# Two reorderings in one in-order slot: the softmax maximum after the window product on VectorE, the softmax exponent behind other short work on ScalarE

## The chip, the cores and the metric

The program runs on one core of a Trainium2 chip. The metric is the device time of the whole program in microseconds, the median of three runs. The engines are named TensorE (PE in the rows; PEld is its weight load), VectorE (DVE), ScalarE (ACT), GpSimd (POOL) and SyncE (SP).

## The reference, cut to what matters

The program runs two layers over 16 images of 128 channels and 56 x 56 pixels. Layer 0 is an attention block over 49 windows of 8 x 8 pixels, each of which attends to four chosen windows, with a depthwise 5 x 5 convolution of V (called lepe) added, and an MLP:

```
att = jnp.einsum('bpqhd,bpkhd->bphqk', q_pix * SCALE, k_sel)
att = jax.nn.softmax(att, axis=-1)
o = jnp.einsum('bphqk,bpkhd->bpqhd', att, v_sel)
...
o = (o + lepe) @ wo_w + wo_b
xh = xh + o
z = gelu(_ln(xh, ln2_g, ln2_b) @ mlp_w1 + mlp_b1, approximate=False) @ mlp_w2 + mlp_b2
```

Layer 1 is a modulated deformable 3 x 3 convolution with 8 groups of 16 channels. Each of the 72 (group, tap) samples of a pixel is a bilinear sample at a learned offset:

```
val = corner(y0i, x0i, ...) + corner(y0i, x0i + 1, ...) + corner(y0i + 1, x0i, ...) + corner(y0i + 1, x0i + 1, ...)
val = val * mask
return einsum("bgckhw,ogck->bohw", val, wr) + b_dcn
```

## The kernel before

**Two images at once.** After a setup, the program runs 17 rounds of a function `body(xi, di)`: layer 0 of image `xi` and layer 1 of image `di = xi - 1`. The first round has no `di`, the last no `xi`, so 15 rounds have both. Each engine has its own `body`, and all of them are written over the same grid of slots: 28 tiles `t` of two image rows, and 9 slots `q` in each, so n = 9 t + q runs from 0 to 251. An engine executes its queue in the written order, and semaphores tie the queues together.

**Layer 1 in a slot.** TensorE's `windows` (L1043) makes 32 small matmuls: column weights ("hats") times map rows, into one of two banks. VectorE's `weigh` (L1608) multiplies the bank by the row weights into `prod`. GpSimd's `add_rows` sums `prod` into samples. In the slots q = 5 to 8 and 0 TensorE's `turn_samples` (L1017) transposes samples of an earlier tile into the spare part of the same bank, and ScalarE's `copy_samples` (L1307) copies them out after `weigh` of that slot. In those slots `weigh` waits for `turn_samples`, in the others for `windows` alone. TensorE's `windows` of slot n waits for `weigh` of slot n - 2 and for the `copy_samples` that read its bank. ScalarE computes the hats of three slots ahead (L1260 Abs and L1264 Relu). Short per-tile steps lie at fixed q: offsets (TensorE L1000, VectorE L1593 at q = 1), `outside` at q = 1, `copy_columns` (L1269) and `row_sizes`, `row_hats` (L1295, L1300) at q = 2, `masks` (L1284) at q = 3, and `relu` (L1313) at q = 6, which waits for the second half of `deform` (L1057), which TensorE does in that slot.

**Attention in a slot.** Window w starts at slot n0 = 59 + 3 w. TensorE computes the scores (L917) in slot n0, VectorE their maximum (`maxes`, L1531) in n0 + 1, ScalarE the exponent (`exps`, L1209, two instructions) in n0 + 1, TensorE transposes it (`turn`, L926) at the end of its slot n0 + 2, ScalarE copies that (L1216) in n0 + 3, TensorE multiplies by V (`pv`, L941) in n0 + 4, and VectorE divides (`scale_heads`, L1536 and L1538) in n0 + 5. The residues are fixed: `maxes` and `exps` fall on q = 0, 3, 6; `turn` and `scale_heads` on q = 1, 4, 7; scores on q = 2, 5, 8. TensorE's scores of window w wait, before they write their bank, for `scale_heads` of window w - 2, which is in the slot just before. The scores come in TensorE's slot right behind `windows` and `turn_samples`; `turn` comes near its end.

**The rest of layer 0.** Seven bands of eight image rows follow each other 21 slots apart, from slot 83 on (band b at 83 + 21 b). Before its start VectorE runs 25 lepe taps (L1552, each with a drain ahead of it, L1551) over 12 slots, two or three in a slot, at the end of the slot. Then ten `post` steps follow, one per slot: `ol` (L1560), the product with wo (L954), layer norm, three MLP matmuls (L967) with their copies `hid` (L1231), the Gelu over all three (L1234, with a table load before and after) in step 7, and the second MLP matmul (L971) in step 8. Step 7 of bands 0 to 5 falls into slots 90, 111, 132, 153, 174, 195, which are all slots of `exps`; in band 6 it is slot 216, behind the last `exps`.

**VectorE's order in a slot** is: offsets, `scale_heads`, `maxes`, `weigh`, flags, then `x_slot` (lepe, post and the rest). **ScalarE's** is: `column_distances` (L1260), `exps`, outside, `copy_columns`, `row_sizes`, the first mask, `relu`, `row_hats`, `x_slot` (copy of the transposed exponent, qkv, post), `copy_samples`, further masks, `column_hats` (L1264).

Of the kernel before, what the change touches and what calls it, by code (L numbers as in the profile page):

```python
# [28 lines left out]
NT = H // 2  # L29
# [7 lines left out]
Q = CPG * 3  # L37
# [19 lines left out]
VT, NP = Q + 5, 5  # L57
# [97 lines left out]
def build(nc, a, out):  # L155
# [9 lines left out]
    with ExitStack() as ctx:  # L165
# [3 lines left out]
        def sem(name):  # L169
            return ctx.enter_context(nc.semaphore(name))  # L170
# [178 lines left out]
        s_vt = sem("samples_turned")  # L349
# [20 lines left out]
        def cnt(i, each, n):  # L370

            return i * each + n if isinstance(i, int) else i[0] * each + (i[1] * each + n)

        def wait(eng, s, n):

            if not (isinstance(n, int) and n <= 0):
                eng.wait_ge(s, n)
# [10 lines left out]
        def tile_of(di, xi, t):  # L388

            return (di, t) if t < NT else (xi, t - NT)  # L390

        def before(di, t, k):

            if di is None or t >= k:
                return di, t - k
            return (None, None) if isinstance(di, int) and di == 0 else (after(di, -1), t - k + NT)

        def pair_of(di, t, q):

            for k in (1, 2):  # L400
                p = k * Q + q - VT
                if 0 <= p < NP:
                    return before(di, t, k) + (p,)
            return None, None, None

        def bank_of(w):
            return (bs, bs2)[w % 2]
# [10 lines left out]
        def qkv_step(n):  # L418
            m = n - Q0
            if 0 <= m < NB * QS and m % QS in STEP:  # L420
                return m // QS, STEP.index(m % QS)
            return None, None

        def post_step(n):
            m = n - P0
            if 0 <= m < NB * BSL and m % BSL <= 9:
                return m // BSL, m % BSL
            return None, None

        def step_of(n, lag):  # L430

            m = n - A0 - lag
            return m // SWIN if 0 <= m < SWIN * P2 and m % SWIN == 0 else None
# [698 lines left out]
        def _(act):  # L1132
# [66 lines left out]
            def v_last(i, b):  # L1199
                bank = (bp, bs)[(7 * b + 6) % 2]  # L1200
                act.wait_ge(s_u, cnt(i, 2 * 49, 2 * (7 * b + 7)))
                act.activation(vb[:, 4:NWIN, :], bank[0:64, 0:3 * C].rearrange("p (w c) -> p w c", c=C),
                               ACT.Copy).then_inc(s_v, 1)

            def exps(i, w):
                act.wait_ge(s_mx, cnt(i, P2, w + 1))
                wait(act, s_tr, cnt(i, P2, w))
                for h in range(2):
                    ex = act.activation(pr[:, h, :], bank_of(w)[:, h * 256:(h + 1) * 256], ACT.Exp,  # L1209
                                        bias=nmx[w % 2][:, h:h + 1])  # L1210
                ex.then_inc(s_ex, 1)

            def copy_turned(i, w):
                act.wait_ge(s_tr, cnt(i, P2, w + 1))
                wait(act, s_pv, cnt(i, HEADS * P2, HEADS * w))
                act.activation(pt[:].rearrange("p h m q -> p (h m q)"), bank_of(w)[:], ACT.Copy).then_inc(s_pt, 1)  # L1216
# [98 lines left out]
            def x_slot(i, n):  # L1315
                w = step_of(n, 3)
                if w is not None:
                    copy_turned(i, w)
                b, k = qkv_step(n)
                if k is not None:  # L1320
                    qkv(i, b, k)
                if n == Q0 + NB * QS:
                    v_last(i, NB - 1)
                b, k = post_step(n)
                if k is not None:
                    post(i, b, k)
                if n == G0 + 1:
                    gate(i)
                b, k = offset_step(n)
                if k is not None:  # L1330
                    offset_features(i, b, k)

            def body(xi, di):
                for t in range(NT):
                    ni, nt = tile_of(di, xi, t + 1)
                    fi, ft = tile_of(di, xi, t + 2)
                    pi, pt_ = before(di, t, 2)
                    for q in range(Q):
                        hi, hg = group_of(di, xi, t * NG + q // CPG + 1)
                        if hi is not None:  # L1340
                            column_distances(hi, hg, q % CPG)
                        w = step_of(t * Q + q, 1) if xi is not None else None
                        if w is not None:
                            exps(xi, w)
                        if fi is not None and q == PXT - 1:
                            outside(fi, ft)
                        if fi is not None and q == PXT:
                            copy_columns(fi, ft)
                        if ni is not None and q == WYH:
                            row_sizes(ni, nt)  # L1350
                        if fi is not None and q == PXT + 1:
                            masks(fi, ft, 0)
                        if pi is not None and q == WD + 1:
                            relu(pi, pt_)
                        if ni is not None and q == WYH:
                            row_hats(ni, nt)
                        if fi is not None and q == PXT - 1:
                            outside_sum(fi, ft)
                        if xi is not None:
                            x_slot(xi, t * Q + q)  # L1360
                        bi, bt, p = pair_of(di, t, q) if di is not None else (None, None, None)
                        if bi is not None:

                            act.wait_ge(s_wm, cnt(di, NT * Q, t * Q + q + 1))
                            copy_samples(bi, bt, p, hb[(t * Q + q) % 2])
                        if fi is not None and q in (PXT + 1, PXT + 2):
                            masks(fi, ft, q - PXT)
                        if hi is not None:
                            column_hats(hi, hg, q % CPG)
# [13 lines left out]
        def _(dve):  # L1383
# [206 lines left out]
            def offsets(i, t):  # L1590
                dve.wait_ge(s_om, cnt(i, NT, t + 1))
                wait(dve, s_vok, cnt(i, NT, t - 3))
                dve.tensor_tensor(pxy[t % 4][:], bm[:, 0:3 * S], padd[:], ALU.add).then_inc(s_pxy, 1)  # L1593
# [5 lines left out]
            def weigh(i, t, q):  # L1599
                if q % CPG == 0:  # L1600
                    wait(dve, s_val, cnt(i, NG * NT, NG * t + q // CPG - 1))
                if q == 0:
                    dve.wait_ge(s_wy, cnt(i, NT, t + 1))
                dve.wait_ge(s_win, cnt(i, 2 * Q * NT, 2 * (t * Q + q + 1)))
                x = hb[(t * Q + q) % 2][:, :, 0:CP * WR * CG].rearrange("p a (m c) -> p a m c", c=CG)
                w = wy[t % 2][:, q * NS:(q + 1) * NS, :].rearrange("p (a j) r -> p a (j r)", a=2)
                o = prod[(t * NG + q // CPG) % 2][:, (q % CPG) * NS:(q % CPG + 1) * NS].rearrange("p (a j) r c -> p a (j r) c", a=2)
                dve.tensor_tensor(o, x, w.unsqueeze(3).to_broadcast([128, 2, CP * WR, CG]), ALU.mult).then_inc(s_wm, 1)  # L1608
# [27 lines left out]
            def body(xi, di):  # L1636
                for t in range(NT):
                    fi, ft = tile_of(di, xi, t + 2)
                    for q in range(Q):
                        n = t * Q + q  # L1640
                        if fi is not None and q == OM + 1:
                            offsets(fi, ft)
                        if xi is not None:
                            w = step_of(n, 5)
                            if w is not None:
                                scale_heads(xi, w)
                            w = step_of(n, 1)
                            if w is not None:
                                maxes(xi, w)
                        if di is not None:  # L1650
                            bi, bt, p = pair_of(di, t, q)
                            if bi is not None:
                                dve.wait_ge(s_vt, cnt(bi, NP * NT, NP * bt + p + 1))
                            weigh(di, t, q)
                        if fi is not None and q == PXT + 2:
                            flags(fi, ft)
                        if xi is not None:
                            x_slot(xi, n)
# [44 lines left out]
```

## Time and profile before

| | |
|---|---|
| median of three runs | 12782.23 us (12779.39 to 12808.23) |
| the profiled execution | 12808.23 us, its span 12806.4 us |
| mean granted TensorE clock | 0.918 |
| busy: TensorE, its weight load | 82%, 62% |
| busy: ScalarE, VectorE, GpSimd | 71%, 61%, 53% |

The span runs from the first to the last instruction; device time is 1.8 us longer. The profiled execution is the slowest of the three runs, 26 us (0.2%) above the median.

### The profile page before, as it was taken

The numbers are of one execution on the slowest core, as the hardware profiler recorded it, in microseconds if no ns is written. First come the engines' busy times: TensorE is split into PE (matmuls) and PEld (weight loads), VectorE is DVE, ScalarE is ACT, GpSimd is POOL, SyncE is SP. The second block draws the span as 40 slices with busy tenths as digits, with TensorE's granted clock in tenths as the row PEclk, the third lists the DMA queues.
The fourth block names the chain that finished last, engine by engine and source line by source line (L and its number), as shares of the span: only waits on it lengthen the run. The fifth ranks groups of instructions, "written<-read, shape, count | busy, mean of one in ns | idle before, by whom it ended". The sixth has DMA issues, their size and how long they took to land.

```text
span 12806.4 us, 500910 instructions
## 1 busy us (share of the span) xinstructions
PE 10472.2 (82%) x187900; PEld 7905.2 (62%) x187900; DVE 7819.6 (61%) x11602; ACT 9063.1 (71%) x19604; POOL 6817.9 (53%) x6194
## 2 busy tenths in 40 slices
PE   3678888888888888888888888888888888841888
PEld 2346666666666666666666666666666666631677
DVE  6456666575665667576665756666575756621754
ACT  1357777777777777777777777777777777731788
POOL 0025555656455555655555564655556565566577
PEclk7789999999999999999999999999999999975998
DMA  4235455545545554554555545555555455421454
GB/s 132 58 89 124 122 126 126 124 124 123 126 122 125 125 124 122 125 127 122 125 124 126 124 122 124 123 125 125 125 123 125 123 124 125 122 65 32 121 134 122
DMA packets 1846524, 1512.65 MB, mean 118 GB/s; under 512 B 1006688, under 2 KB 1381984, under 8 KB 1841568
## 3 DMA queue, kind: packets, MB, share of 16 engines
q1 hardware_dynamic: 1834468, 1474.31, 46.7%
q8 instruction: 1549, 25.38, 0.9%
q14 instruction: 1291, 10.58, 0.3%
q0 software_dynamic: 9216, 2.38, 0.2%
HBM read 1297.68 MB, written 178.25 MB: 115 GB/s over the span
## 4 chain that ended last, share of the span: by engine, by line
PE 44%; DVE 12%; issue 11%; ACT 10%; DVEq 8%; SPq 4%; POOL 3%; POOLq 3%; DMA 2%; ACTq 1%
PE windows L1043 10%; PE bank_small L1000 7%; PE bank_small L1057 5%; DVE bank_post L1552 5%; DVEq L1551 5%; PE windows L1017 4%; PE bank_post L971 3%; DVE prod L1608 3%; PE bank_scores L917 3%; ACT hats L1260 2%; POOL gbuf L772 2%; DVEq L1537 2%; PE bank_scores L926 2%; ACT hats L1264 2%; PE bank_post L967 2%
## 5 line engine op out<-in xcount | busy, mean ns | idle before, releaser
L1608 DVE TENSOR_TENSOR prod<-windows,wy 128x640 f32<-128x640 f32 x4032 | 3294.7, 820 | 2995.6 <-PE windows L1017 2240.6
L695 POOL TENSOR_TENSOR prod<-prod 128x768 f32<-128x768 f32 x1344 | 2468.7, 1837 | 4061.8 <-DVE prod L1608 4059.6
L1043 PEld LDWEIGHTS windows<-fx,hats 64*64 64x64 f32 x129024 | 2651.8, 138 | 1417.4 <-issue 1314.0
L1043 PE MATMUL windows<-fx,hats 64*64 64x80 f32 x129024 | 3312.9, 242 | 190.0 <-issue 61.9
L1260 ACT ACTIVATE hats<-hats,cst 128x512 f32<-128x512 f32 x4032 | 2875.3, 713 | 341.7 <-DMA hats<-sample_columns 287.6
L1264 ACT ACTIVATE hats<-hats 128x512 f32<-128x512 f32 x4032 | 2509.0, 622 | 0.5
L1552 DVE SCALAR_TENSOR_TENSOR bank_post<-xpad,lepw,bank_post 128x448 f32<-128x448 f32 x2688 | 1851.9, 689 | 222.2 <-issue 1.3
L1000 PE MATMUL bank_small<-wom,ofp 128*128 128x216 f32 x8064 | 1751.1, 354 | 65.2 <-ACT rt L1313 64.3
L697 POOL TENSOR_TENSOR prod<-prod 128x384 f32<-128x384 f32 x1344 | 1479.3, 1101 | 197.2 <-issue 7.9
L700 POOL TENSOR_TENSOR val<-prod 128x384 f32<-128x384 f32 x1344 | 1439.9, 1071 | 269.0 <-issue 229.2
L1000 PEld LDWEIGHTS bank_small<-wom,ofp 128*128 128x128 f32 x8064 | 1433.4, 194 | 121.6 <-issue 83.1
L1307 ACT ACTIVATE valt<-windows 128x256 f32<-128x256 f32 (+1 forms) x2240 | 807.2, 360 | 913.3 <-DVE prod L1608 894.5
L1017 PE MATMUL windows<-cst,val 128*128 128x128 f32 x4032 | 968.6, 314 | 428.1 <-POOLq L790 424.6
L1057 PE MATMUL bank_small<-valt,wdcn 128*128 128x128 f32 x8064 | 1150.5, 291 | 17.4 <-issue 12.2
L1057 PEld LDWEIGHTS bank_small<-valt,wdcn 128*128 128x128 f32 x8064 | 1077.3, 206 | 64.2 <-issue 23.9
L917 PE MATMUL bank_scores<-ksel,qbd 128*128 128x256 f32 x3136 | 903.6, 414 | 166.5 <-DVE ob L1538 72.8
L1209 ACT ACTIVATE pr<-bank_scores,nmx 128x256 f32<-128x256 f32 x1568 | 654.9, 469 | 385.8 <-DVE nmx L1531 385.7
L1017 PEld LDWEIGHTS windows<-cst,val 128*128 128x128 f32 x4032 | 435.3, 145 | 651.7 <-POOLq L790 422.0
L1502 DVE SCALAR_TENSOR_TENSOR xw<-xpad,posw,xw 128x896 f32<-128x896 f32 (+1 forms) x395 | 727.4, 1841 | 36.1
L917 PEld LDWEIGHTS bank_scores<-ksel,qbd 128*128 128x128 f32 x3136 | 578.9, 206 | 266.0 <-issue 193.1
L926 PE MATMUL bank_scores<-cst,pr 128*128 128x128 f32 x3136 | 530.1, 295 | 253.7 <-ACT pr L1209 253.7
L676 POOL TENSOR_SCALAR pxy<-pxy 128x72 f32<-128x72 f32 x448 | 181.5, 405 | 1016.3 <-DVE pxy L1593 859.9
(196 smaller groups left out, 12334.6 us busy)
## 6 DMA issues: line engine op xcount, KB each, us to landing
hats<-sample_columns SPq DMA_DIRECT2D x2688, 336.0 KB
ksel<-k_windows SPq DMA_DIRECT2D x3136, 32.0 KB
vsel<-v_windows SPq DMA_DIRECT2D x3136, 32.0 KB
fx<-map_columns SPq DMA_DIRECT2D x64, 420.0 KB
xpad<-in_x SPq DMA_DIRECT2D x17, 1568.0 KB, 11.4
q_windows<-qb SPq DMA_DIRECT2D x112, 224.0 KB, 3.4
k_windows<-kb SPq DMA_DIRECT2D x112, 224.0 KB, 3.6
v_windows<-vb SPq DMA_DIRECT2D x112, 224.0 KB, 3.2
```

Source lines behind the costliest of these rows:

```text
L695: pool.tensor_tensor(v[:, :, 0:n], v[:, :, 0:n], v[:, :, n:2 * n], ALU.add)
L697: pool.tensor_tensor(v[:, :, 0], v[:, :, 0], v[:, :, 1], ALU.add)
L700: pool.tensor_tensor(val[t % 2][:, g * GS * CG:(g + 1) * GS * CG].rearrange("p (s c) -> p s c", c=CG), v[:, :, 0], v[:, :, 2 if n == 3 els ...
L917: mm = pe.matmul(bank_of(w)[:, h * 256:(h + 1) * 256], qbd[:, j, 2 * h:2 * h + 2, :].rearrange("p h q -> p (h q)"), ksel[s][:], start=True ...
L1000: mm = pe.matmul(bm[:, 0:3 * S], ofp[:, at:at + TP], wom[:, k, :], start=(k == 0), stop=(k == KK - 1))
L1017: mm = pe.transpose(bank[:, k % 2, SPARE:SPARE + 128], val[t % 2][:, k * 128:(k + 1) * 128], ident)
L1043: last[h] = pe.matmul(o[m], hat[:, m], fx[XP * h:XP * h + XP, g, row:row + WR, :].rearrange("p r c -> p (r c)"), start=True, stop=True)
L1057: mm = pe.matmul(bm[:, 216:344], wdcn[:, k, :], valt[t % 2][:, k, :], start=(k == 0), stop=(k == KK - 1))
L1260: act.activation(chunk(n, c), chunk(n, c), ACT.Abs, bias=const("xneg")).then_inc(s_cab, 1)
L1264: act.activation(chunk(n, c), chunk(n, c), ACT.Relu, scale=-1.0, bias=1.0).then_inc(s_hat, 1)
L1552: dve.scalar_tensor_tensor(out=olv, in0=v, scalar=lepw[:, k:k + 1], in1=olv, op0=ALU.mult, op1=ALU.add)
L1608: dve.tensor_tensor(o, x, w.unsqueeze(3).to_broadcast([128, 2, CP * WR, CG]), ALU.mult).then_inc(s_wm, 1)
```

## The change

In ScalarE's slot `exps` moves from the place behind `column_distances` into `x_slot`, between the copy of the transposed exponent and `qkv`; in a slot it thus comes behind outside, `copy_columns`, `row_sizes`, the first mask, `relu` and `row_hats`. In VectorE's slot `weigh`, with the wait ahead of it, moves from behind `scale_heads` and `maxes` to ahead of them. No instruction is added, removed or resized.

```
@@ ScalarE, x_slot
                 w = step_of(n, 3)
                 if w is not None:
                     copy_turned(i, w)
+                w = step_of(n, 1)
+                if w is not None:
+                    exps(i, w)
                 b, k = qkv_step(n)
@@ ScalarE, body
                             column_distances(hi, hg, q % CPG)
-                        w = step_of(t * Q + q, 1) if xi is not None else None
-                        if w is not None:
-                            exps(xi, w)
                         if fi is not None and q == PXT - 1:
                             outside(fi, ft)
@@ VectorE, body
                             offsets(fi, ft)
+                        if di is not None:
+                            bi, bt, p = pair_of(di, t, q)
+                            if bi is not None:
+                                dve.wait_ge(s_vt, cnt(bi, NP * NT, NP * bt + p + 1))
+                            weigh(di, t, q)
                         if xi is not None:
                             w = step_of(n, 5)
                             if w is not None:
                                 scale_heads(xi, w)
                             w = step_of(n, 1)
                             if w is not None:
                                 maxes(xi, w)
-                        if di is not None:
-                            bi, bt, p = pair_of(di, t, q)
-                            if bi is not None:
-                                dve.wait_ge(s_vt, cnt(bi, NP * NT, NP * bt + p + 1))
-                            weigh(di, t, q)
```

## Rows read from the trace of the kernel before

**Rows 1.** The page, busy time of each engine: us (share of the span) x instructions.

```profile
PE 10472.2 (82%) x187900; PEld 7905.2 (62%) x187900; DVE 7819.6 (61%) x11602; ACT 9063.1 (71%) x19604; POOL 6817.9 (53%) x6194
```

**Rows 2.** Who waited for whom, TensorE: microseconds in total, times, longest.

```profile
PE bank_post L971 <- ACT hid L1234: 258.4, 112, 3.8
PE bank_scores L926 <- ACT pr L1209: 253.7, 178, 4.6
...
PE bank_scores L917 <- DVE ob L1538: 72.8, 120, 1.2
...
PE windows L1043 <- ACT valt L1307: 56.7, 25, 5.2
...
PE windows L1043 <- DVE prod L1608: 33.3, 37, 2.0
```

**Rows 3.** Groups by line, VectorE, then ScalarE: busy, mean ns | idle before.

```profile
L1608 DVE TENSOR_TENSOR prod<-windows,wy 128x640 f32<-128x640 f32 x4032 | 3294.7, 820 | 2995.6 <-PE windows L1017 2240.6 <-PE windows L1043 609.9 <-issue 115.8
...
L1531 DVE TENSOR_REDUCE nmx<-bank_scores 128x2 f32<-128x512 f32 x784 | 537.2, 685 | 146.2 <-PE bank_scores L917 146.0
...
L1209 ACT ACTIVATE pr<-bank_scores,nmx 128x256 f32<-128x256 f32 x1568 | 654.9, 469 | 385.8 <-DVE nmx L1531 385.7
```

**Rows 4.** One line's instructions: the gate's step, once in each image.

```profile
L1582 DVE TENSOR_SCALAR pool<-pool x16: 143/144/154, 783.4 to 12244.2; 128x1 f32<-128x1 f32 x16
```

**Rows 5.** Timeline, slots 117 to 121: start, duration, instruction, idle before it.

```profile
4859.84 0.68 DVE L1531 TENSOR_REDUCE nmx<-bank_scores 128x2 f32<-128x512 f32 x1
4859.95 0.33 PE L1017 MATMUL windows<-cst,val 128*128 128x128 f32 x1
...
4860.56 0.82 DVE L1608 TENSOR_TENSOR prod<-windows,wy 128x640 f32<-128x640 f32 x1
...
4862.80 0.66 PE L926 MATMUL bank_scores<-cst,pr 128*128 128x128 f32 x4
...
4863.76 0.23 DVE L1538 TENSOR_TENSOR ob<-bank_scores,rinv 128x64 f32<-128x64 f32 x1
4863.90 0.81 DVE L1608 TENSOR_TENSOR prod<-windows,wy 128x640 f32<-128x640 f32 x1
...
4864.13 1.10 PE L917 MATMUL bank_scores<-ksel,qbd 128*128 128x256 f32 x4
...
4868.44 0.68 DVE L1531 TENSOR_REDUCE nmx<-bank_scores 128x2 f32<-128x512 f32 x1
4869.04 0.81 DVE L1608 TENSOR_TENSOR prod<-windows,wy 128x640 f32<-128x640 f32 x1
4869.16 0.84 ACT L1209 ACTIVATE pr<-bank_scores,nmx 128x256 f32<-128x256 f32 x2 [0.90 <-DVE nmx L1531]
...
4870.05 0.66 PE L926 MATMUL bank_scores<-cst,pr 128*128 128x128 f32 x4 [1.41 <-ACT pr L1209]
```

**Rows 6.** Timeline around the MLP copy of slot 130, the same image.

```profile
4896.28 0.63 ACT L1231 ACTIVATE hid<-bank_post,cols 128x448 f32<-128x448 f32 x1
...
4896.97 1.02 PE L967 MATMUL bank_post<-yw,w 128*128 128x448 f32 x2 [0.42 <-ACT hid L1231]
```

**Rows 7.** Timeline around the Gelu of slot 132, the same image.

```profile
4903.84 1.16 PE L1057 MATMUL bank_small<-valt,wdcn 128*128 128x128 f32 x8
4904.27 0.84 ACT L1209 ACTIVATE pr<-bank_scores,nmx 128x256 f32<-128x256 f32 x2
...
4905.04 0.37 ACT L1313 ACTIVATE rt<-bank_small,cols 128x128 f32<-128x128 f32 x1
4905.47 1.28 ACT L1234 ACT_TABLE_LOAD   x1
...
4908.14 2.52 PE L971 MATMUL bank_post<-hid,w 128*128 128x448 f32 x6 [0.96 <-ACT hid L1234]
```

**Rows 8.** Stretches: busy time of each engine, then PEclk, DMA share, GB/s.

```profile
4850.80:4911.00 60.20, 53.81 (x1049) 41.42 (x1048) 43.75 (x73) 47.89 (x103) 31.57 (x30) 1.00 0.47 120
4976.50:4985.50 9.00, 7.39 (x154) 6.16 (x153) 8.35 (x15) 7.53 (x18) 5.35 (x5) 0.81 0.56 136
```

More of the change, by code:

```diff
@@ L1318, in x_slot @@
                     copy_turned(i, w)
+                w = step_of(n, 1)
+                if w is not None:
+                    exps(i, w)
                 b, k = qkv_step(n)
@@ L1341, in body @@
                             column_distances(hi, hg, q % CPG)
-                        w = step_of(t * Q + q, 1) if xi is not None else None
-                        if w is not None:
-                            exps(xi, w)
                         if fi is not None and q == PXT - 1:
@@ L1642, in body @@
                             offsets(fi, ft)
+                        if di is not None:
+                            bi, bt, p = pair_of(di, t, q)
+                            if bi is not None:
+                                dve.wait_ge(s_vt, cnt(bi, NP * NT, NP * bt + p + 1))
+                            weigh(di, t, q)
                         if xi is not None:
@@ L1649, in body @@
                                 maxes(xi, w)
[L1650 to L1654, printed above, removed]
                         if fi is not None and q == PXT + 2:
```

## The prediction

> **What bounds the kernel now.** I read the page first, then the waits of TensorE, the groups by line, and at last the timeline slot by slot. The page says that TensorE is busy for 82% of the span, ScalarE for 71%, VectorE for 61% [rows 1]. So TensorE sets the pace, and only what makes TensorE wait counts. Its waits that touch the change are four: for the Gelu (258.4 us), of `turn` for `exps` (253.7 us), of the scores for `scale_heads` (72.8 us), and of `windows` for `weigh` or `copy_samples` (33.3 and 56.7 us) [rows 2]. The first three stand behind work that the change puts later, the last behind work that it puts earlier. VectorE on its side idles 2995.6 us before `weigh`, most of it for TensorE's `turn_samples` [rows 3]: in the quiet slots `maxes` and `scale_heads` lie inside that wait.
>
> A round lasts (12244.2 - 783.4) / 15 = 764 us [rows 4], and the schedule repeats in every one; 15 rounds have both images. The first round has no `weigh` and nothing in ScalarE's slot that `exps` could fall behind until its last tiles, and the last has no attention. So: sum per round x 15.
>
> **The change part by part.** Nothing is added; three things come later and one earlier. I follow the slots from 117 on, which are lepe slots, where VectorE has no spare time.
>
> *First, VectorE loses a cover.* In slot 117 `maxes` runs 4859.84 to 4860.52 while TensorE's `turn_samples` ends at 4860.28; `weigh` starts at 4860.56 [rows 5]. With `weigh` first, VectorE stands from 4859.84 on for the same `turn_samples`, `weigh` still runs at 4860.56 to 4861.38, and `maxes` follows to 4862.07. VectorE is 0.7 us late from here on (the price of one `maxes`, 0.685 us [rows 3]), until a slot in which it idles again. `exps` takes 0.84 us (two of 469 ns [rows 3]) and would end near 4862.95, where `turn` wants to start at 4862.80: 0.2 us of TensorE.
>
> *Second, `scale_heads` falls behind `weigh`.* In slot 118 it ended at 4863.99 and the scores started at 4864.13 [rows 5]; it is now late by 0.7 + 0.8 = 1.5 us and ends near 4865.4. TensorE, itself 0.2 late, would have the scores ready at 4864.3 and waits until about 4865.5: it is now 1.4 us behind.
>
> *Third, `maxes` falls behind `weigh`.* In slot 120 `turn` already waited 1.41 us for `exps`, `exps` 0.90 us for `maxes`, and `maxes` ran at 4868.44 right ahead of `weigh` [rows 5]. `maxes` is late by 0.7 + 0.8, so `turn` starts 1.5 us later than 4870.05. TensorE is 1.4 late by then anyway, so this adds only 0.1: the same 1.5 us seen twice. It is paid once per lepe stretch, since after it TensorE is late by more than VectorE is. There is one stretch for each of the seven bands. Not all of it stays: where TensorE's next wait is for something that isn't late, that wait takes a part back. The least that stays is VectorE's own lateness, 0.7 us; the most is the 1.5 us and the 0.1 of a `turn` in a slot behind. I followed bands 0 to 6 through their slots and found values from 0.7 (band 0, whose lepe lies half in a stretch in which ScalarE waits for the load of the hats) to 1.6 (bands 1 and 4), 1.15 us in the mean: 7 x 1.15 = 8.1 us, with 4.9 and 11.2 as bounds.
>
> *Fourth, the Gelu.* In slot 132 `exps` ran at 4904.27 to 4905.11, while `relu` waited for `deform`, which ended at 4905.00; `relu` followed, the table load came at 4905.47, and TensorE waited 0.96 us for the Gelu [rows 7]. Now `relu` goes first, still at 4905.04, and `exps` behind it, with no cover: +0.75 us on the table load, the Gelu and TensorE. In the slots with q = 0 (bands 0 and 3) `exps` was there before `weigh` was done and now waits for `weigh` and `maxes`, about the same 0.75. At q = 3 (bands 1 and 4) ScalarE arrives later than `maxes` even now: 0.05. Four at 0.75 and two at 0.05: 3.1 us.
>
> *Fifth, the copies of the MLP.* In slot 130 `hid` (4896.28) came right behind `exps` and TensorE's next MLP matmul waited 0.42 us for it [rows 6]. Where `exps` of that slot comes 0.7 us later than TensorE is late anyway, `hid` does so too. Unknown in detail: nothing (if TensorE is late enough) to 0.82 us (a whole `weigh` [rows 3]) in each of bands 1, 2, 4 and 5; I take 0.6: 2.3 us.
>
> *What it gives.* `weigh` is done earlier where VectorE is behind. Its whole possible worth is what TensorE waits for it and for `copy_samples`, 33.3 + 56.7 = 90 us [rows 2] in all rounds. But in the stretch of [rows 5] no `windows` waits, and `copy_samples` now stands behind a later `exps` at q = 0 and 6. I take nothing, and 90 us as the bound of the gain.
>
> *Moving `exps` alone* costs nothing but in the Gelu slots: elsewhere it lets the first mask (q = 3) go into a wait of ScalarE, which is worth nothing on TensorE.
>
> Sum: 8.1 + 3.1 + 2.3 = 13.5 us per round, 202 us in 15.
>
> *The clock.* In 4850.8 to 4911.0 the granted clock was 1.00, with stalls of up to 1.4 us; in 4976.5 to 4985.5, a stretch of the next band's lepe, 0.81 [rows 8]. 0.918 over the span means 16% of the time at 1.2 GHz instead of 2.4. The new waits are next to old ones (the scores' 1.2 us, then `turn`'s 1.4 within 6 us), so more stretches will fall to half. TensorE's waits grow by 202 us; if the half-clock time, 0.16 x 12806 = 2100 us, grew by a tenth and half of that were lost, it would be 105 us; if it doesn't grow, nothing. I take 30. The Trainium skill (TensorE: Matmul & The Clock Gate, Why this matters for your kernels) asks for no idle gaps between bursts of matmuls, as they bring the clock down; by that rule the change has a second price beyond the waits, and the rows agree as far as the clock differs between stretches.
>
> 12782 + 202 + 30 = **13014 us**. (The profiled execution, on whose rows the sum stands, is 26 us above the median; 232 us on its own 12808 would be 13040, within the range.)
>
> **The rivals.** (a) *Hidden: no change.* VectorE and ScalarE are at 61% and 71%, TensorE is the bound, and late `exps` have a slot and more until `turn`. In slots without lepe that is so. Against it: `turn` waits 178 times for `exps` already, and the 0.90 us that ScalarE waits for `maxes` in slot 120 says which engine is late [rows 2, 5]. Time: 12782. The Trainium skill (Perfetto Trace Analysis, Identifying the Most-Contended Engine) says to work on the engine with the highest occupancy; taken as a forecast, that rule gives this rival, as neither engine touched is that one. (b) *Faster.* `weigh` early frees the bank for `windows`, `copy_samples` and GpSimd's sums. It decides if the waits of `windows` were the ones that TensorE pays: at most 90 us, 12692; more likely half, 12740. For it: all of VectorE's products come no later than before where it is behind. Against it: they are at most 33.3 us of TensorE's waits. (c) *Only one half bites:* the VectorE delays are given back at the next wait (TensorE's Gelu waits absorb them), and the Gelu term stays: 3.1 x 15 = 47 us, up to 100 with a part of the lepe term: 12830 to 12880. (d) *More than the sum:* each lepe stretch pays both at the scores and at `turn` (7 x 1.4 x 15 = 147 more) with the clock at its upper bound: up to 13230.
>
> **How the numbers follow.** The forecast (13014, its own range 12920 to 13120) 0.62; (d) 0.12; (c) 0.14; (a) 0.06; (b) 0.06. What a measurement of this kernel can tell from no change is about 0.3%, 38 us. Slower: 0.62 + 0.12 + 0.13 of (c) = 0.87 (some of (c) is below 0.3%); same 0.07; faster 0.06. The range, 12860 to 13160, leaves out (a), (b), part of (c) and the far part of (d).
>
> **What would show it.** Right: a lepe stretch (slots 114 to 134) longer by 2 to 3 us; `turn`'s wait for `exps` and the scores' wait for `scale_heads` up, the latter most (from 72.8 us to over 150); VectorE's idle before `weigh` near its old sum or higher; TensorE's wait for the Gelu from 258 to about 300; and ScalarE's `copy_samples` no longer waiting for `weigh`. Step by step: `scale_heads` in slot 118 ends after 1.2 us of wait of the scores; in slot 132 the table load comes 0.75 us later behind `relu`. Wrong: a round that stays at 764 us means that the delays were covered, by (a); the lepe stretches unchanged and only the Gelu later, (c); a fall of `windows`' waits with a shorter round, (b).

## The result, and the profile after

The changed kernel takes 13001.2 us in the median (12987.5 to 13008.9, four runs) against 12792.6 us in the median of the kernel before, of which a fourth run was made beside it: a ratio of 1.0162, 95% interval [1.0144, 1.0179], or 209 us more. In a second group of runs the same pair gave 1.0174 [1.0161, 1.0187]. The forecast was 13014 us.

The page, busy time of each engine, of the kernel after:

```profile
PE 10503.3 (81%) x187900; PEld 7917.3 (61%) x187900; DVE 7816.0 (60%) x11602; ACT 9003.0 (69%) x19604; POOL 6818.7 (53%) x6194
```

Every engine executes the same number of instructions as in [rows 1]; the span has grown from 12806.4 to 12982.3 us. Where the growth is shows in the gate's step of each image, which answers to [rows 4]:

```profile
L1582 DVE TENSOR_SCALAR pool<-pool x16: 142/145/153, 785.2 to 12434.7; 128x1 f32<-128x1 f32 x16
```

A round is (12434.7 - 785.2) / 15 = 776.6 us, 12.6 more than before's 764.05. Fifteen of them make 189 us, the whole growth of the profiled span and a little more: the part ahead of them grew by 2 us, and the tail behind them is 15 us shorter. TensorE in these fifteen rounds, before and then after (length of the stretch, busy time of each engine, then PEclk, DMA share, GB/s):

```profile
783.40:12244.20 11460.80, 9581.27 (x174446) 7260.38 (x174450) 7114.10 (x10705) 8396.15 (x18199) 6375.80 (x5779) 0.93 0.49 120
```

```profile
785.20:12434.70 11649.50, 9629.91 (x174446) 7291.37 (x174450) 7110.66 (x10705) 8338.67 (x18199) 6376.50 (x5779) 0.93 0.48 118
```

Of the 189 us, 140 are idle time of TensorE. The other 49 are longer matmuls: 9629.9 us busy instead of 9581.3 for the same 174446 of them. So most of the loss is waiting, and about a quarter is matmuls at the lower level of the granted clock. (Both rows round the clock to 0.93; over the whole trace it is 0.918 before and 0.916 after. The part on the clock below shows a stretch of it.)

Who waited for whom, TensorE, after (us in total, times, longest):

```profile
PE bank_scores L926 <- ACT pr L1209: 662.7, 177, 424.6
PE bank_post L971 <- ACT hid L1234: 300.6, 112, 3.8
...
PE bank_scores L917 <- DVE ob L1538: 210.6, 241, 1.2
...
PE bank_post L967 <- ACT hid L1231: 49.6, 66, 1.0
PE windows L1043 <- ACT valt L1307: 48.4, 23, 5.0
...
PE bank_small L1000 <- ACT rt L1313: 47.0, 16, 4.9
...
PE windows L1043 <- DVE prod L1608: 21.3, 38, 1.3
```

Against [rows 2], the scores' wait for `scale_heads` has gone from 72.8 to 210.6 us and the wait for the Gelu from 258.4 to 300.6. The first row needs care: one wait of 424.6 us, in which one tile of the whole program takes GpSimd's general path, is now counted there (before it fell on another instruction). Without it `turn` waits 238.1 us for `exps`, a little less than the 253.7 before. The waits for `weigh` and `copy_samples`, the gain that was to be had, fell from 33.3 + 56.7 to 21.3 + 48.4, 20 us. Two more waits fell: L954 for VectorE's `ol` from 74.1 to 54.8 us, and L1000 for `relu` from 64.3 to 47.0.

VectorE's `weigh`, ScalarE's `exps`, after (busy, mean ns | idle before):

```profile
L1608 DVE TENSOR_TENSOR prod<-windows,wy 128x640 f32<-128x640 f32 x4032 | 3297.6, 821 | 3313.0 <-PE windows L1017 2420.4
...
L1209 ACT ACTIVATE pr<-bank_scores,nmx 128x256 f32<-128x256 f32 x1568 | 654.2, 469 | 557.4 <-DVE nmx L1531 557.2
```

`weigh` costs the same 821 ns, but VectorE now stands idle ahead of it for 3313.0 us instead of 2995.6 [rows 3]: the cover that `maxes` lost. `exps` waits 557.2 us for `maxes` instead of 385.7.

The timeline of the same five slots as [rows 5] (117 to 121, the same image), after:

```profile
4933.23 0.33 PE L1017 MATMUL windows<-cst,val 128*128 128x128 f32 x1
...
4933.84 0.82 DVE L1608 TENSOR_TENSOR prod<-windows,wy 128x640 f32<-128x640 f32 x1
...
4934.58 0.68 DVE L1531 TENSOR_REDUCE nmx<-bank_scores 128x2 f32<-128x512 f32 x1
...
4935.30 0.84 ACT L1209 ACTIVATE pr<-bank_scores,nmx 128x256 f32<-128x256 f32 x2 [1.43 <-DVE nmx L1531]
...
4936.19 0.66 PE L926 MATMUL bank_scores<-cst,pr 128*128 128x128 f32 x4
...
4937.01 0.81 DVE L1608 TENSOR_TENSOR prod<-windows,wy 128x640 f32<-128x640 f32 x1
...
4938.36 0.22 DVE L1538 TENSOR_TENSOR ob<-bank_scores,rinv 128x64 f32<-128x64 f32 x1
...
4938.73 1.10 PE L917 MATMUL bank_scores<-ksel,qbd 128*128 128x256 f32 x4 [1.18 <-DVE ob L1538]
...
4943.04 0.68 DVE L1531 TENSOR_REDUCE nmx<-bank_scores 128x2 f32<-128x512 f32 x1
...
4943.76 0.84 ACT L1209 ACTIVATE pr<-bank_scores,nmx 128x256 f32<-128x256 f32 x2 [0.76 <-DVE nmx L1531]
...
4944.65 1.02 PE L926 MATMUL bank_scores<-cst,pr 128*128 128x128 f32 x4 [1.41 <-ACT pr L1209]
```

Read it against the start of `turn_samples` (L1017), which started at 4859.95 before and at 4933.23 now. `weigh` follows it by 0.61 us in both. `maxes`, which was ahead of it, is now behind. The scores, 4.18 us after `turn_samples` before, come 5.50 us after it now, with a wait of 1.18 us for `scale_heads` that was not there. `turn` of slot 121 waits 1.41 us in both traces, but comes 11.42 us after `turn_samples` instead of 10.10. The loss entered at the scores and `turn`'s wait only carries it on. This is also why the total of `turn`'s waits did not grow.

### The profile page after: what moved, and what is told of

It is laid out like the page before. It is cut to its first block, busy times and chain, and to the rows that moved or that the text cites. A ratio compares the mean times of both kernels' runs of the same rounds, so it can differ in the third digit from the quotient of the medians.

```text
span 12982.3 us, 500910 instructions
## 1 busy us (share of the span) xinstructions
PE 10503.3 (81%) x187900; PEld 7917.3 (61%) x187900; DVE 7816.0 (60%) x11602; ACT 9003.0 (69%) x19604; POOL 6818.7 (53%) x6194
## 4 chain that ended last, share of the span: by engine, by line
PE 49%; issue 11%; DVE 10%; ACT 9%; DVEq 6%; SPq 5%; POOLq 4%; POOL 4%; DMA 2%; ACTq 1%
PE windows L1043 11%; PE bank_small L1000 7%; PE bank_small L1057 6%; PE windows L1017 5%; PE bank_scores L917 4%; DVE bank_post L1552 4%; DVEq L1551 3%; PE bank_post L971 3%; POOL gbuf L772 2%; POOLq L696 2%; PE bank_scores L926 2%; DVE prod L1608 2%; ACT hats L1260 2%; PE bank_post L967 1%; ACT hats L1264 1%
## 5 line engine op out<-in xcount | busy, mean ns | idle before, releaser
L1608 DVE TENSOR_TENSOR prod<-windows,wy 128x640 f32<-128x640 f32 x4032 | 3297.6, 821 | 3313.0 <-PE windows L1017 2420.4
L1000 PE MATMUL bank_small<-wom,ofp 128*128 128x216 f32 x8064 | 1750.3, 354 | 47.7 <-ACT rt L1313 47.0
L1000 PEld LDWEIGHTS bank_small<-wom,ofp 128*128 128x128 f32 x8064 | 1435.4, 194 | 92.2 <-issue 53.8
L1307 ACT ACTIVATE valt<-windows 128x256 f32<-128x256 f32 (+1 forms) x2240 | 808.7, 361 | 781.8 <-DVE prod L1608 766.3
L917 PE MATMUL bank_scores<-ksel,qbd 128*128 128x256 f32 x3136 | 925.2, 422 | 298.0 <-DVE ob L1538 210.6
L1209 ACT ACTIVATE pr<-bank_scores,nmx 128x256 f32<-128x256 f32 x1568 | 654.2, 469 | 557.4 <-DVE nmx L1531 557.2
L1017 PE MATMUL windows<-cst,val 128*128 128x128 f32 x4032 | 967.4, 314 | 9.3 <-issue 5.0
L926 PEld LDWEIGHTS bank_scores<-cst,pr 128*128 128x128 f32 x3136 | 404.8, 153 | 878.6 <-ACT pr L1209 722.9
```

The lines of the kernel that those rows point to most:

```text
L917: mm = pe.matmul(bank_of(w)[:, h * 256:(h + 1) * 256], qbd[:, j, 2 * h:2 * h + 2, :].rearrange("p h q -> p (h q)"), ksel[s][:], start=True ...
L1000: mm = pe.matmul(bm[:, 0:3 * S], ofp[:, at:at + TP], wom[:, k, :], start=(k == 0), stop=(k == KK - 1))
L1017: mm = pe.transpose(bank[:, k % 2, SPARE:SPARE + 128], val[t % 2][:, k * 128:(k + 1) * 128], ident)
```

## The experiments

Every kernel was timed beside the kernel before on the same chip; ratios are to that one, and a loss in microseconds is the difference of the medians unless it says "by the ratio".

The next table divides the fifteen rounds of each profiled execution as above, each against the profiled execution of the kernel before: how much longer they are, and how much of that is idle time and how much busy time of TensorE, whose matmuls are the same in all. It stands on one execution of each kernel. The one of the kernel before had a granted clock of 0.918, at the low end of what that kernel had in its other executions (0.917 to 0.925), so the last column is rather too small than too large.

| kernel | rounds longer by, us | TensorE idle | TensorE busy |
|---|---|---|---|
| the change | 189 | 140 | 49 |
| the change again (e11) | 189 | 134 | 54 |
| e1 | 281 | 190 | 91 |
| e2 | 0 | 8 | -8 |
| e3 | 318 | 142 | 176 |
| e4 | 10 | 33 | -23 |
| e9 | 61 | 21 | 40 |
| e10 | 212 | 88 | 124 |
| e5 | 126 | 87 | 39 |
| e6 | 73 | 66 | 7 |
| e7 | -17 | -87 | 70 |
| e12 | 10 | -22 | 31 |
| e13 | 10 | -34 | 44 |

### VectorE's half, ScalarE's half

```
e1: only VectorE's slot is changed:  weigh, scale_heads, maxes
e2: only ScalarE's slot is changed:  exps behind copy_turned, in x_slot
```

> VectorE's half alone: weigh ahead of scale_heads and maxes, exps at its old place on ScalarE. Theory A (VectorE's order makes the loss: a lost cover of 0.7 us, and 0.8 us of weigh ahead of maxes and of scale_heads): nearly the whole of the change's +209 us, +180 to +220, since the Gelu is then late because exps waits for the late maxes whichever place it has. Rival B (the loss is made by ScalarE's order, exps behind relu ahead of the Gelu): at most +60. Rival C (the two halves only hurt together): near 0.

Measured: 13081.6 us, ratio 1.0243 [1.0223, 1.0264], +307 us.

> ScalarE's half alone: exps in x_slot, VectorE in its old order. Theory A: only the Gelu slots with q = 6 (bands 2 and 5) pay, where exps loses the cover of relu's wait: 2 x 0.75 x 15 = +22 us, within 0 to +40. Rival B: +100 or more. A gain would say that the short work put ahead of exps fills ScalarE's wait for maxes.

Measured: 12791.5 us, ratio 1.0019 [1.0008, 1.0031], +24 us by the ratio.

VectorE's order makes the loss, and ScalarE's alone costs what was expected of the two Gelu slots, within its interval of 10 to 40 us. But VectorE's half alone is about 98 us worse than the whole change, which none of the three theories had said: ScalarE's move, a small loss alone, is a gain once `maxes` is late. What it gives shows in ScalarE's waits, of the kernel with VectorE's half (`exps` in its old place):

```profile
ACT pr L1209 <- DVE nmx L1531: 948.9, 670, 16.9
```

against 557.2 us in the change. There `exps` stands at the head of ScalarE's slot and holds everything behind it, `relu` at q = 6 first of all, and TensorE's offsets matmul in the slot after waits for that. TensorE's `L1000` in the same kernel, after the bar the idle time ahead of it:

```profile
L1000 PE MATMUL bank_small<-wom,ofp 128*128 128x216 f32 x8064 | 1755.4, 355 | 106.4 <-ACT rt L1313 106.0 <-DVE flag L1597 0.3
```

106.0 us, against 47.0 in the change and 64.3 before: this wait alone is 59 us longer. Not all of it is a loss, since other waits are shorter: in the rounds of e1 TensorE idles 50 us more than in those of the change, and its matmuls take 42 us longer.

### Which of the two is late: `maxes` or `scale_heads`

```
e3:  scale_heads, weigh, maxes      (ScalarE as before)
e4:  maxes, weigh, scale_heads      (ScalarE as before)
```

> VectorE: scale_heads, weigh, maxes; ScalarE as before. Theory A: maxes is late by its lost cover and by weigh, so turn in the lepe stretches starts 1.3 to 1.5 us late and the Gelu 0.75: +150 to +200 us, scores wait little more for scale_heads than before (72.8 us to about 100). Rival D (scale_heads behind weigh is what costs, through the scores): under +80.

Measured: 13135.3 us, ratio 1.0291 [1.0275, 1.0308], +361 us.

> VectorE: maxes, weigh, scale_heads; ScalarE as before. Theory A: no cover is lost and exps is as early as before; the scores wait 0.7 to 0.8 us more for scale_heads once in a lepe stretch, in part taken back at turn's wait of 1.4 us: +20 to +85 us. Rival D: +120 or more. With full give-back: 0.

Measured: 12809.8 us, ratio 1.0036 [1.0022, 1.0049], +36 us by the medians, +46 by the ratio.

A late `maxes` is what costs; a late `scale_heads` by itself costs a tenth of that. TensorE's waits for it say how both can be, of the kernel with late heads alone:

```profile
PE bank_scores L917 <- DVE ob L1538: 247.6, 281, 1.3
PE bank_scores L926 <- ACT pr L1209: 170.0, 179, 3.7
```

The scores wait 175 us more than before, and `turn` 84 us less: what is lost at one wait is in part taken back at the next, as long as `maxes` is on time. The +361 us of e3 lie far above the 150 to 200 expected. The expectation left out two things: `exps` at the head of ScalarE's slot holds `relu` and the rest, as in e1 (L1000 waits 108.4 us for it), and the matmuls get slower. In the rounds of e3 TensorE idles 142 us more than before, just under the expected range, and is busy 176 us more with the same matmuls. That is also how e3 can be 54 us above e1: its rounds are 37 us longer than those of e1, with 48 us less idle time and 85 us more busy time. The granted clock was 0.906 to 0.908 in all five executions of e3 and 0.915 to 0.918 in those of e1. Why this order gets the lower clock is not shown.

### Where `maxes` is late

```
e9:   scale_heads, then weigh and maxes; weigh first only if q == 3,
      else behind maxes            (ScalarE as before)
e10:  the same, weigh first only if q in (0, 6)
```

> weigh goes ahead of maxes in the slots with q = 3 alone (between scale_heads and maxes), where weigh waits for windows only and no cover is lost; all else as before. Theory A (the loss is made of weigh's 0.82 us ahead of maxes at q = 3 and of a lost cover at q = 0 and 6): turn after the lepe slots waits 0.8 us longer, 7 x 0.8 x 15 = +85 us, and a little at the other q = 3 slots; +70 to +130. Rival E (nearly all is the lost cover, VectorE idling ahead of weigh in q = 0 and 6): under +40.

Measured: 12884.3 us, ratio 1.0099 [1.0084, 1.0115], +118 us.

> weigh goes ahead of maxes in the slots with q = 0 and q = 6 alone, where weigh waits for turn_samples and VectorE idles; all else as before. Theory A: VectorE late by 0.7 in each lepe stretch, turn with it, four Gelus of 0.75 and relu held behind exps at q = 6: +120 to +260; together with the kernel of q = 3 alone about the +361 of maxes late everywhere. Rival F (q = 3 decides): under +80. Rival E: +250 or more.

Measured: 13003.5 us, ratio 1.0187 [1.0174, 1.0201], +238 us.

Both terms exist: `weigh` of 0.82 us put ahead of `maxes` where nothing idles, and the cover that is lost where `weigh` waits for `turn_samples`. 118 + 238 = 356 us, against 361 measured with both, each of them known to about 20 us. In the profiled executions the two are 4.1 and 14.1 us per round, in the order that the timeline gives (three of nine slots have `maxes`, and two of them lose a cover). In both, more than half is not waiting but longer matmuls (40 of 61 us, 124 of 212), which the prices in the expectations, made of waits alone, did not have.

### The Gelu slots, and the lepe slots

```
def old_order(n):      # e5, the Gelu slots
    return post_step(n)[1] == 7

def old_order(n):      # e6, the lepe slots
    return len(lepe_taps(n)[1]) > 0
...
ScalarE:  exps at its old place where old_order(n), else in x_slot
VectorE:  weigh last where old_order(n), else first
```

> The change, but with the old order of both engines in the seven slots of a round in which the Gelu starts (90, 111, 132, 153, 174, 195, 216). Theory A: the Gelu term goes away, 3.1 x 15 = 47 us, so +150 to +175 over the kernel before, and TensorE's wait for the Gelu falls from 300.6 back to about 258 us. Rival (the Gelu's lateness is given back at the next wait anyway): stays at +209.

Measured: 12946.1 us, ratio 1.0151 [1.0136, 1.0166], +193 us by the ratio, +180 by the medians.

> The change itself, in one group with the other kernels of this call. Expected: +209 again, within +180 to +230. With the kernel that has the old order in the Gelu slots (1.0151 of before), it shows whether the Gelu's 42 us of longer waits are a loss of their own (ratio near 1.018 here) or are given back (near 1.015).

Measured: 12997.1 us, ratio 1.0174 [1.0161, 1.0187], +222 us by the ratio.

The wait for the Gelu, the changed order everywhere (first) and not in the Gelu slots (second; its lines stand three lower):

```profile
PE bank_post L971 <- ACT hid L1234: 300.7, 112, 3.8
```

```profile
PE bank_post L974 <- ACT hid L1237: 258.8, 112, 3.8
```

The wait goes back to what it was, 42 us less. The difference in time between the two kernels, each by its ratio, is 0.0023 x 12780 = 29 us, with about 25 us of uncertainty either way; against the first measurement of the change, 1.0162, it is only 14 us. So the times alone hardly show that the Gelu's wait is a loss of its own. The traces speak for it: in the rounds of e5 TensorE idles 47 us less than in those of e11 (87 against 134), about the 42 by which the Gelu's wait fell. The interval of e5, 174 to 212 us, touches the expected 150 to 175 only at its edge.

> The change, but with the old order of both engines in the slots in which VectorE runs lepe taps (12 of 21 slots in each band). Theory A (the loss is made where VectorE is the engine that ends last, in the lepe stretches, and what is left is the Gelu): +40 to +100 over the kernel before. Rival G (the lost cover is carried into the lepe stretch from the quiet slots, or the price is paid at the post steps): +150 or more.

Measured: 12883.3 us, ratio 1.0078 [1.0063, 1.0093], +100 us by the ratio.

With the old order in the lepe slots 122 of the 222 us are gone. The first part of the sum said 8.1 x 15 = 121 us. What is left in TensorE's waits is mainly the Gelu (300.8 us, 42 more than before) and the copies of the MLP (48.7 us, 29 more); the scores' wait for `scale_heads` is back at 72.5 us.

### Three versions that were to be faster

```
e7:   the kernel before, but ScalarE's copy of the transposed exponent
      behind column_distances, ahead of copy_columns and row_sizes
e12:  VectorE: weigh, scale_heads(step_of(n, 4)), maxes(step_of(n, 0)),
      and only then x_slot with the lepe taps  (lags 4, 0 instead of 5, 1)
e13:  e12 and e7 together
```

> The kernel before with another reordering: ScalarE's copy of the transposed exponent moves from x_slot to the place behind column_distances, ahead of copy_columns, row_sizes and row_hats, behind which it keeps TensorE's product with V waiting 1.2 us at q = 3 (244.7 us in 240 waits). Theory A (what ends last in a lepe stretch is VectorE, so a wait of TensorE taken away ahead of turn's wait comes back there): that wait goes to near 0, turn's wait grows by more than half of it, and the time falls by 40 to 120 us. Rival (TensorE is the bound and each of its waits is worth itself): -200 to -245.

Measured: 12783.7 us, ratio 1.0015 [1.0006, 1.0024], +19 us by the ratio.

The product with V hardly waits for the copy any more: 1.3 us in all instead of 244.7. These took its place:

```profile
PE bank_scores L926 <- ACT pr L1209: 362.9, 178, 5.8
...
PE bank_post L954 <- DVE ol L1560: 109.9, 48, 7.3
PE windows L1043 <- issue: 107.5, 175, 3.1
```

`turn` for `exps` grew by 109 us, L954 for `ol` by 36 and the issue time ahead of `windows` by 46. So much of the wait came back at other places, but not all: in the rounds TensorE idles 87 us less than before. Its matmuls took 70 us longer, at a granted clock of 0.912 to 0.914 in all executions against 0.919 to 0.925 of the kernel before beside them. The two together leave nothing: the rival that each of TensorE's waits is worth itself fell, and so did the milder theory, which gave 40 to 120 us by the waits alone.

> A version that follows from theory A: VectorE's slot is weigh, scale_heads, maxes, and only then the lepe taps, with scale_heads and maxes taken from the slot after (lags 4 and 0 instead of 5 and 1), when TensorE has just made what they read; ScalarE as before. Theory A: turn no longer waits for exps and the scores no longer for scale_heads (253.7 and 72.8 us), and as VectorE's own work in a lepe stretch stays, up to half comes back at ol: -60 to -200 us against the kernel before. Rival (VectorE's work bounds the lepe stretch whatever its order, so every wait taken away comes back at ol): -20 to +20. Or VectorE idles for scores that are not ready: slower.

Measured: 12826.3 us, ratio 1.0039 [1.0025, 1.0053], +50 us by the ratio.

> The same with ScalarE's copy of the transposed exponent behind column_distances, which alone changed nothing, since turn's wait grew by 109 us. If VectorE's order was what gave it back, the two together are worth 60 to 200 us more than VectorE's order alone; if VectorE's work bounds the stretch, nothing more.

Measured: 12848.1 us, ratio 1.0054 [1.0041, 1.0067], +69 us by the ratio.

TensorE in slots 120 to 122 of e12, the stretch in which `turn` waited 1.41 us before:

```profile
4878.19 0.43 PE L941 MATMUL bank_scores<-pt,vsel 128*32 128x64 f32 x16 [1.65 <-ACT pt L1216]
...
4879.96 0.66 PE L926 MATMUL bank_scores<-cst,pr 128*128 128x128 f32 x4 [0.40 <-ACT pr L1209]
...
4883.57 1.35 PE L1057 MATMUL bank_small<-valt,wdcn 128*128 128x128 f32 x10 [1.01 <-DVE flag L1597]
```

`turn`'s wait fell to 0.40 us, as meant, and the 1.01 us came back at the next work of VectorE's that TensorE needs, the flag of slot 121, which comes behind the `scale_heads`, two lepe taps and the `weigh` that VectorE had still to do. In the whole trace `turn`'s wait fell by 106 us and the scores' wait for `scale_heads` by 56, while the wait of the product with V rose by 75 and that for the flag by 51 (and `maxes` waited 54 us more for scores that were not ready, the third possibility that the expectation names). In the rounds of e12 the idle time of TensorE is only 22 us less, and its matmuls take 31 us more. So in a lepe stretch, where VectorE's work bounds, the order of that work mostly chooses at which wait TensorE pays, and what is gained in idle time is lost again to the clock. The +50 us of e12 lie outside both ranges that had been named for it; e13 brings nothing more, as was expected if VectorE's work bounds. None of the three beats the kernel before.

## Why the prediction was right, point by point

**A round, 13.5 us longer by the waits.** Measured 12.6 in all, and only 140 / 15 = 9.3 of it is idle time of TensorE. The waits that were forecast came nearly as large as forecast: the scores' and `turn`'s 138 - 16 = 122 us for 121, the Gelu's 42 for 47, the MLP copies' 30 for 34. But the gain was put at nothing, and three waits fell by 57 us: `windows`' 20, `ol`'s 19, and the offsets matmul's for `relu` 17. So the waits made 140 us where the sum had 202, and the clock made 49 in the rounds where 30 were put on for it. The two misses have opposite signs; that 13014 lies within 13 us of the 13001 measured is in part luck. The range held 209 and 222 us.

**The lost cover, and `scale_heads` behind `weigh`.** In slots 117 and 118 the steps can be checked one by one: `weigh` not earlier (0.61 us after `turn_samples` in both traces), the scores waiting about 1.2 us (1.18), TensorE about 1.4 us behind (1.32), and `turn`'s own wait of 1.41 us unchanged, the same time seen twice. The scores' wait was forecast to rise to over 150 us in all; it is 210.6. That `turn`'s total would rise too was wrong: it fell by 16 us, for the reason given in the prediction itself. (The `turn` that the prediction puts in slot 120 is TensorE's in slot 121.)

**What it costs in a band.** The mean of 1.15 us fits e6 (122 us against 121) and the waits. The agreement with e6 is in part luck, though: of the 116 us by which the rounds of e6 are shorter than those of e11, 69 are idle time of TensorE and 47 are matmuls at a better clock. The spread over the bands did not fit. The second product with the MLP's weights is followed by VectorE's L1571, whose starts are 21 slots apart. Before, bands 3, 4 and 5, and after, the same image:

```profile
4974.31 0.68 DVE L1571 SCALAR_TENSOR_TENSOR xw<-bank_post,cols,xw 128x448 f32<-128x448 f32 x1 [3.06 <-PE bank_post L971]
...
5039.51 0.68 DVE L1571 SCALAR_TENSOR_TENSOR xw<-bank_post,cols,xw 128x448 f32<-128x448 f32 x1 [6.87 <-PE bank_post L971]
...
5103.16 0.69 DVE L1571 SCALAR_TENSOR_TENSOR xw<-bank_post,cols,xw 128x448 f32<-128x448 f32 x1 [3.67 <-PE bank_post L971]
```

```profile
5052.85 0.68 DVE L1571 SCALAR_TENSOR_TENSOR xw<-bank_post,cols,xw 128x448 f32<-128x448 f32 x1 [4.63 <-PE bank_post L971]
...
5118.79 0.68 DVE L1571 SCALAR_TENSOR_TENSOR xw<-bank_post,cols,xw 128x448 f32<-128x448 f32 x1 [6.16 <-PE bank_post L971]
...
5185.04 0.68 DVE L1571 SCALAR_TENSOR_TENSOR xw<-bank_post,cols,xw 128x448 f32<-128x448 f32 x1 [3.63 <-PE bank_post L971]
```

In this image the step to band 4 was 65.20 us and is 65.94, so it grew by 0.74; the step to band 5 grew from 63.65 to 66.25, by 2.60. One image is not typical: by the same starts in all fifteen rounds, the steps to bands 1 to 6 grew by 2.1, 3.4, 1.7, 1.5, 2.9 and 1.4 us in the mean. Their mean of 2.2 us is the lepe stretch longer by 2 to 3 us that was named as a sign. Band 4, with a Gelu at q = 3, was to pay the most of a lepe stretch (1.6) and 2.1 to 2.3 us with its MLP copy; it pays two thirds of that. The stretch from band 6 to the next round's band 0, which was to pay 0.7 and a Gelu, did not grow (0.4 us less in the mean).

**The Gelu.** Around slot 132 after, as [rows 7] before:

```profile
4979.32 1.16 PE L1057 MATMUL bank_small<-valt,wdcn 128*128 128x128 f32 x8
...
4980.51 0.37 ACT L1313 ACTIVATE rt<-bank_small,cols 128x128 f32<-128x128 f32 x1 [0.66 <-PE bank_small L1057]
4980.78 0.83 ACT L1209 ACTIVATE pr<-bank_scores,nmx 128x256 f32<-128x256 f32 x2
...
4981.68 1.28 ACT L1234 ACT_TABLE_LOAD   x1
```

`relu` first, `exps` behind it, the table load 2.36 us after the start of `deform`'s matmuls instead of 1.63: 0.73 us, forecast 0.75. The total wait rose by 42 us, forecast 47. What it is worth in time is known only as far as e5 shows it.

**The MLP copy.** After, in slot 130, as [rows 6]:

```profile
4971.76 0.64 ACT L1231 ACTIVATE hid<-bank_post,cols 128x448 f32<-128x448 f32 x1
...
4972.45 1.02 PE L967 MATMUL bank_post<-yw,w 128*128 128x448 f32 x2 [0.99 <-ACT hid L1231]
```

0.99 us of wait instead of 0.42, so 0.57 for a forecast of 0.6; in all rounds 49.6 us instead of 19.6, 30 us for a forecast of 2.3 x 15 = 34.

**`exps` moved alone.** "Costs nothing but in the Gelu slots": +24 us [+10, +40] for 22 (two of the six, with VectorE in its old order). What the prediction didn't see is that the move is a gain of about 98 us once `maxes` is late (e1); it forecast the whole right without knowing that one of its halves repairs part of the other.

**`copy_samples`** was to wait for `weigh` no longer. It still waits 766.3 us in 777 waits (after; before 894.5), so this sign was wrong: in the slots q = 5, 7 and 8 no `exps` stands ahead of it. TensorE's own wait for it is small, 48.4 us in all against 56.7 before.

**The clock.** 30 us were added, and 105 us were the bound. The mean granted clock of the whole trace is 0.916 instead of 0.918, and TensorE's busy time grew by 31 us over the whole trace, by 49 in the fifteen rounds. The profiled execution of the kernel before was its slowest, and the loss by the medians, 209 us, is larger than the profiled one, 176, so the price may be higher still. A single stretch shows how it comes about: `turn` of slot 121 took 0.66 us in [rows 5] and 1.02 us after. The granted clock after, ahead of it and behind it:

```profile
4938.00:4944.00 6.00, 3.29 (x103) 2.60 (x103) 5.50 (x10) 4.46 (x12) 2.81 (x2) 1.00 0.26 65
4945.70:4948.00 2.30, 2.30 (x36) 2.04 (x37) 2.06 (x6) 1.94 (x5) 0.18 (x1) 0.50 0.81 219
```

It falls from 1.00 to 0.50, from the higher to the lower level, behind waits of 1.18, 1.21 and 1.41 us, of which the first is new; before, the same slots ran at 1.00. Half-clock time is (1 - 0.918) x 2 x 12806 = 2100 us before and (1 - 0.916) x 2 x 12982 = 2181 after, 4% more, where the bound took a tenth; half of the added 81 us are 40, near the 31 of longer matmuls. So the step held, and its size was somewhat low. The Trainium skill (TensorE: Matmul & The Clock Gate, Why this matters for your kernels) asks for no long idle gaps between bursts of matmuls; the trace agrees that gaps bring the clock down, though those around slot 121 are shorter than the ones that the Trainium skill names there. In the experiments this price is the larger one where `maxes` alone is late: 176 of 318 us in e3.

**The rival of the most-contended engine** fell. VectorE at 61% was behind in the lepe slots, 12 of 21, and there it was the bound; the average over the span hid that. The Trainium skill (Perfetto Trace Analysis, Optimization Strategy) speaks of regimes in which the most-contended engine changes; the trace agrees, with the scores waiting 1.18 us for VectorE in a lepe slot. The prediction also took the rule of highest occupancy by the busy time of the matmuls (82%). The Trainium skill (Perfetto Trace Analysis, Identifying the Most-Contended Engine) judges TensorE's headroom by its weight loads and by its share of peak, though. The weight loads are at 62% [rows 1], below ScalarE's 71%; read so, the rule points at an engine that the change does touch, and does not give this rival.

## What to carry to other kernels

In an in-order queue, ask of both instructions that change places what each waits for in every kind of slot: `maxes` was free inside the wait of `weigh`, and behind it cost its own length and held whatever stood behind it. And where two engines take turns at being the bound, don't count the waits of the busier one as gains: a wait of 245 us of TensorE's was taken away in e7, some 156 us came back at other waits, its matmuls took 70 us longer, and the time did not fall. Look at the busy time of equal work as well as at the waits; a quarter of this change's loss, and more than half of e3's, stands there.

## What the runs showed that was not expected

Two halves of a reordering can differ in sign by company: the move of `exps` costs 24 us alone and saves about 98 us next to the late `maxes`. The costs of late `maxes` add up (118 at q = 3 and 238 at q = 0 and 6, 361 together), while late `scale_heads` costs 46 us alone and, next to late `maxes`, is followed by a time 54 us lower (e1 against e3). That difference is in the length of the same matmuls, at a granted clock of 0.915 against 0.908, and not in the waits; what in the order of the slots makes the clock differ stays open.
